# Value matmuls one and two tiles at a time, behind the fourth maximum of a step

**Profile.** The page is one execution under the profiler, slowest core; times in us unless marked ns, Lnnn a source line. Parts: engine busy times, 40 slices in busy tenths (PEclk is TensorE's granted clock), DMA queues, the critical chain, the costliest instruction groups (busy, mean ns, idle before and its releaser), DMA issues.

```text
span 1641.4 us, 39159 instructions
## 1 busy us (share of the span) xinstructions
PE 1489.7 (91%) x10468; PEld 859.4 (52%) x10468; DVE 1401.3 (85%) x3402; ACT 1363.4 (83%) x2693; POOL 1196.1 (73%) x2062
## 2 busy tenths in 40 slices
PE   3699999999999999999999999999996888988986
PEld 1345555555555555555555555555542666666664
DVE  5878998888888888888888888988863899999996
ACT  2368898888888888888888888888886788888886
POOL 3556777777777777777777777777645788889885
PEclk9999999999999999999999999999997999999998
DMA  4433334333433343333333333333320011111111
GB/s 143 139 107 101 94 108 110 91 105 105 113 94 92 105 112 91 105 105 105 103 91 105 98 106 91 109 101 111 88 77 1 20 37 31 35 37 31 34 37 39
DMA packets 115155, 139.70 MB, mean 85 GB/s; under 512 B 8586, under 2 KB 101479, under 8 KB 114596
## 3 DMA queue, kind: packets, MB, share of 16 engines
q1 hardware_dynamic: 113508, 134.43, 29.2%
q10 hardware_dynamic: 1600, 4.72, 0.8%
HBM read 68.81 MB, written 70.31 MB: 85 GB/s over the span
## 4 chain that ended last, share of the span: by engine, by line
PE 50%; POOL 20%; issue 11%; DVE 8%; ACT 3%; POOLq 2%; DMA 1%; DVEq 0%; SPq 0%; ACTq 0%
PE maxima_ps L442 13%; PE heads_ps L475 11%; PE scores_ps L459 10%; PE work_ps L373 5%; PE scores_ps L1263 4%; POOL qkv_tokens L1509 3%; DVE maxima L694 3%; POOL probs L1459 2%; PE work_ps L392 2%; PE work_ps L382 2%; POOL h_centred L1004 2%; DVE resid L746 2%; PE work_ps L1281 2%; POOL shift_rest L966 1%; POOL channels L1477 1%
## 5 line engine op out<-in xcount | busy, mean ns | idle before, releaser
L694 DVE TENSOR_REDUCE maxima<-maxima_ps 125x1 f32<-125x375 f32 x1536 | 798.7, 542 | 93.8 <-PE maxima_ps L442 80.0
L531 ACT ACTIVATE probs<-scores_ps 125x750 f32<-125x750 f32 x768 | 592.8, 796 | 94.6 <-PE scores_ps L459 90.9
L442 PE MATMUL maxima_ps<-stacks 96*125 96x375 bf16 x1536 | 537.6, 356 | 32.3 <-DVE maxima L694 24.2
L442 PEld LDWEIGHTS maxima_ps<-stacks 96*125 96x125 bf16 x1536 | 206.2, 136 | 375.1 <-DVE maxima L694 235.2
L459 PE MATMUL scores_ps<-stacks 99*125 99x375 bf16 x1536 | 376.3, 326 | 5.0 <-ACT probs L531 3.1
L475 PE MATMUL heads_ps<-probs,values 125*32 125x375 f32 x3072 | 323.4, 493 | 0.8 <-ACT probs L531 0.8
L459 PEld LDWEIGHTS scores_ps<-stacks 99*125 99x125 bf16 x1536 | 208.4, 138 | 43.8 <-ACT probs L531 9.8
L1391 DVE SCALAR_TENSOR_TENSOR stacks<-scores_ps,f_gate_up_scale,probs 125x512 f32<-125x512 f32 x192 | 136.1, 747 | 12.0 <-ACT probs L1325 10.3
L1325 ACT ACTIVATE probs<-scores_ps,f_gate_up_scale 125x512 f32<-125x512 f32 x192 | 131.4, 685 | 13.7 <-PE scores_ps L1263 9.9
L1459 POOL TENSOR_SCALAR probs<-stacks,f_product_small 125x1024 f32<-125x1024 f32 x96 | 107.1, 1116 | 20.6 <-DVE f_product_small L1408 12.5
L1399 DVE TENSOR_REDUCE f_product_amax<-stacks 125x1 f32<-125x1024 f32 x96 | 116.2, 1211 | 2.3
(11 more groups left out here) (129 smaller groups left out, 2707.2 us busy)
## 6 DMA issues: line engine op xcount, KB each, us to landing
stacks<-q_scratch SPq DMA_DIRECT2D x64, 562.5 KB, 4.6
q_scratch<-parts SPq DMA_DIRECT2D x64, 281.2 KB, 3.0
stacks<-k_scratch SPq DMA_DIRECT2D x64, 281.2 KB, 5.2
q_scratch<-parts SPq DMA_DIRECT2D x64, 187.5 KB, 3.6
out<-qkv_tokens SPq DMA_DIRECT2D x32, 375.0 KB
k_scratch<-parts SPq DMA_DIRECT2D x32, 281.2 KB, 3.1
x_sb<-x SPq DMA_DIRECT2D x32, 187.5 KB, 4.6
k_scratch<-parts SPq DMA_DIRECT2D x32, 187.5 KB, 3.6
```

What stands on the lines that cost most here:

```text
L442: nc.tensor.matmul(maxima_ps[0:P, u % 2, 0:T], q_stack[parity][0:ROWS, head, tile_cols(t)], k_stack[parity][0:ROWS, head // 2, :], start=T ...
L531: nc.scalar.activation(probs[:, n % TILES, 2 * k:2 * k + 2, :], scores_ps[0:P, k, :, 0:T], ACT.Exp, scale=float(D) ** -0.5).then_inc(probs ...
L694: nc.vector.tensor_reduce(maxima[:, t, head:head + 1], maxima_ps[0:P, u % 2, 0:T], axis=AX.X, op=ALU.max)\
```

**Old kernel.**

| what | value |
|---|---|
| median of three runs | 1639.75 us |
| the profiled execution, its own time | 1643.22 us |
| its span in the trace | 1641.4 us |
| mean granted clock of TensorE | 0.989 |
| busy: PE, DVE, ACT, POOL | 91%, 85%, 83%, 73% |
| one iteration in steady state (600.65 to 637.32) | 36.67 us |

**Reference program.**

```python
sim = jnp.einsum('bghnd,bhsd->bghns', q, k) / scale
attn = jax.nn.softmax(sim, axis=-1)
out = jnp.einsum('bghns,bhsd->bghnd', attn, v)
```

**Modification.** The fourth maximum of a step is issued ahead of the value matmuls. The first tile of each group of three is weighed alone at the end of the step after it; the second and third are weighed one behind the other at the end of the step after the third. A step whose number leaves 2 when divided by 3 has no value matmuls. `TILES` is 3 and `STEPS` is 12.

```diff
                     slot(2 * n + 1, it)
                     if live(it, MAXIMA):
                         score_for_maximum(n, 2, m, 1 - parity)
-                    if n > 0 and live(it, SCORES):
+                    if live(it, MAXIMA):
+                        score_for_maximum(n, 3, m, 1 - parity)
+                    if n % TILES == 1 and live(it, SCORES):
+                        weigh_values(n - 1, s, parity)
+                    if n > 0 and n % TILES == 0 and live(it, SCORES):
+                        weigh_values(n - 2, s, parity)
                         weigh_values(n - 1, s, parity)
                     if n == 0 and live(it, OUTPUT):
+                        weigh_values(STEPS - 2, it + OUTPUT, 1 - parity)
                         weigh_values(STEPS - 1, it + OUTPUT, 1 - parity)
-                    if live(it, MAXIMA):
-                        score_for_maximum(n, 3, m, 1 - parity)
```

**After the run.** Run time went up by 6.9%.

The changed kernel takes 1753.55 us (median of four runs, 1749.57 to 1756.06) where the kernel before takes 1639.73 us: a ratio of 1.069, 95% interval 1.0668 to 1.0712. It is 114 us slower.

What follows compares the result with a forecast made beforehand. TensorE's order was taken to set the time, VectorE and ScalarE having some 11% of room. Minus 1.2 plus 1.5 us, carried as plus 0.2 us an iteration with ScalarE's wait partly hidden, times 32 is 6 us: 1646 us, range 1606 to 1678.

Steps and rivals of the forecast that it cites:

- slower was likelier than faster: Whole kernel: chance of slower 0.50, of faster 0.38, of within 0.2% 0.12.
- the fourth maximum standing until VectorE has read the second: TensorE at the fourth maximum: its bank read must come without the group in front; plus 1.5 us an iteration.
- the step of the backward scan: VectorE, still scanning at 611.4, reads the second maximum only at about 612.15: TensorE stands some 0.7 us.
- four others: Steps with no work between second and third maximum: perhaps 0.2 us lost in each, 0.8 us an iteration.
- savings of 1.2 us: TensorE, an iteration: 0.8 us from groups following another without a switch, plus 0.4 us of the shift_parts idle time at step 0.
- The steps without a group: Every third step: runs at VectorE's four reductions plus extras, so its shortening is not kept in full; no size given.
- The saving by fewer groups: TensorE: twelve value groups become eight; 0.2 us saved for each of four following another without a switch, 0.8 us an iteration.
- the weight load of the fourth maximum: TensorE behind a value group: this load was said to be exposed, a reason for the 0.2 us saved a group.
- TensorE's wait for shift_parts: Step 0: the pair lands where TensorE idled 0.79 us; half counted as saved, 0.4 us.
- The wait of copy_heads: ScalarE: the pair ends about 0.9 us later, so copy_heads, before without wait, waits a few tenths, partly hidden.
- The end of the range: Whole kernel: the slowest time allowed for, 1678 us, against a likeliest 1646 us.

**Why the prediction was wrong.**

The main cause of the 114 us is the new order of TensorE's matmuls on a queue of only two banks between TensorE and VectorE. Issuing the fourth maximum directly behind the third takes away the value matmuls that had filled the time until its bank was read, and puts them, with the next piece of other work, into one long stretch that has no maximum in it. So TensorE waits ahead of the fourth maximum, and VectorE, which can have only two maxima of 0.54 us in front of it, runs dry behind it. With four banks for maxima, taken from the score tiles at the price of half the scores, the changed kernel took 1640.4 us and the kernel before 1615.3 us: 25 us apart in place of 114. With the fourth maximum moved ahead of the value matmuls and one group left in each step, the kernel lost 75 us; with the groups paired and the fourth maximum left behind them, 38 us. The cause of the remaining 25 us stays open; TensorE's waits for the shared work bank, 0.83 us an iteration with four banks, have their size.

The Trainium skill (Perfetto Trace Analysis, section Matmuls) says that independent groups of matmuls should rotate through different banks of PSUM, so that emptying one overlaps the matmuls of the next. This case agrees and shows the limit: two banks rotate in both kernels, and with two the same reordering cost 114 us, with four 25 us, so whether two are enough depended here on how evenly the matmuls were spaced.

Point by point:

- That slower was likelier than faster, by way of the fourth maximum standing until VectorE has read the second, was right. Its size was the failing step: the sum priced it at 0.7 us in the step of the backward scan plus some 0.2 us in each of four others, 1.5 us an iteration, against savings of 1.2 us. The trace after has the first of these, as 0.76 us, but in all 64.2 us of TensorE's waits for a reduction in 900 us, six waits and 2.9 us an iteration (900 us hold 22.4 iterations of 40.12 us), where before it was 14.5 us in 900, 0.6 an iteration. Steps without other work between second and third maximum lost up to 0.60 us, not 0.2, and a step with such work lost 0.33 us. These waits grew by 2.3 us of the 3.44 us that an iteration lost. (The sum itself has a slip: 1.5 less 1.2 is 0.3 us, and ScalarE's wait was to come on top, but 0.2 us was carried on; it is 3 us in all.)
- The second failing step was to leave the far side of the queue out of the sum. Nothing was charged for VectorE running dry behind the group, though its idle times of 1.08, 1.59, 1.61 and 1.29 us, one behind each pair of an iteration (the third until the piece of other work behind the pair was done), are the plainest lines of the trace after. VectorE's work an iteration stayed at 32.5 us, while its idle time went from 4.2 to 7.6 us. Where VectorE has stood it is late for the next maxima, and TensorE waits for it there; how much of TensorE's waits comes about so no run separates. Halving the number of columns that a reduction reads (542 to 350 ns) took 58 us from the loss, with two banks as before.
- The steps without a group were named, and their saving said not to be kept in full, with no term for it. In one of them the fourth maximum stands 0.60 us, in the changed kernel and in the one whose pairs stay ahead of the fourth maximum alike. Behind two others TensorE waits until the shared work bank is emptied: 0.26 and 0.24 us in one iteration of the trace after, 0.52 and 0.34 us with four banks.
- The saving by fewer groups was put at 0.8 us an iteration. From the start of the group to the next matmul a pair holds TensorE for 1.40 us and two single groups for 2 x 0.77 us: 0.14 us a pair, 0.56 us an iteration. The reason given, that the weight load of the fourth maximum is exposed behind a group, is not in the rows named for it; in the trace before that load, at 612.21 us, came after 0.61 us without a load, and what released it by the profile was VectorE's read of the second maximum. The Trainium skill (TensorEngine Tiling (Array Packing), section Key Properties) says that a change of the tiling mode drains TensorE, which is what one switch in place of two would avoid. The trace agrees in so far as 0.14 us a pair are saved; that they are this drain no run here shows. TensorE's wait for shift_parts, of which the pair was to fill 0.4 us, fell from 18.6 to 6.9 us in 900, 0.76 to 0.31 us an iteration, as forecast.
- The wait of copy_heads was forecast as a few tenths that are partly hidden. It came out at 78.2 us in 900, 0.88 us each. It is not where the loss comes from: with the copies of three of four groups moved behind the next exponential 72 us of that wait were gone, 89 us of waits for TensorE stood ahead of other instructions of ScalarE, and the kernel took 1761.8 us.
- The end of the range, 1678 us, lies 32 us above the forecast, 1 us an iteration, and 76 us below what was measured. A range that ends where the named terms end does not cover a term left out.

**What to carry to other kernels.**

Where two engines are joined by a queue of two buffers, count the time between successive issues into that queue, not the work: the longest stretch without an issue should stay under what two buffers hold (here 2 x 0.54 us), or the reader runs dry, and issues close together make the writer stand. Here 1.02 us in the kernel before left no gap in the reductions, and 1.56 to 2.19 us left VectorE dry for 0.58 to 1.59 us. A filler that looks like overhead between two issues may be what spaces them; merging or moving it must be priced on both ends of the queue. More buffers make the order matter less: with four banks the same reordering cost 25 us in place of 114, and the kernel before became 1.6% faster, though here the two further banks were had only by giving up half of the scores.

**What the runs showed of the hardware.**

In the profiled execution of the changed kernel a pair ran at half the speed in two of 31 distances between iterations, one of 41.55 us among neighbours of 40.1 us and another of 41.68 us. The first:

```profile
476.61 0.57 PE L442 MATMUL maxima_ps<-stacks 96*125 96x375 bf16 x1 [0.60 <-DVE maxima L698]
477.11 2.73 PE L475 MATMUL heads_ps<-probs,values 125*32 125x375 f32 x16
```

The pair took 2.73 us in place of 1.47, and the granted clock in 477.2 to 479.7 us was 0.50, the lower of the two levels (1.2 of 2.4 GHz). TensorE had waited 0.60 us twice in the 3 us ahead of it, but so it had in the other iterations, which kept the full clock; what set it off stays open. Two more pairs of 2.73 us stand at 1305.95 and 1339.93 us, where the attention runs out. At 1.3 to 1.5 us an occurrence the four make at most 6 of the 114 us. The kernel with ScalarE's copies moved has four such iterations, of 41.9 to 42.2 us, and the one with the groups paired alone has two, of 39.3 and 39.4 us.
